# First adapters half started inside the first attention, early keys and four score banks in the second attention: a Flamingo-like decoder on one core of Trainium2

## The chip, the cores and the metric

The kernel is one program on 1 core of one Trainium2 chip. The metric is device time in microseconds (us), lower is better: the median over runs. The engines are TensorE (PE in the rows, its weight loads PEld), VectorE (DVE), ScalarE (ACT), GpSimd (POOL) and the queue of SyncE (SP), which here issues all DMAs.

## What is computed

An x of 8 batches, 128 tokens, width 256 passes four layers. Each adds a gated cross attention to a context of the same size, and then a gated feed-forward block; each of these eight stages starts from the layernorm of x.

```
x = x + tanh(g_xattn[0]) * L0_xattn(layernorm(x), ctx, ...)   # linear attention, 16 heads
x = x + tanh(g_ffn[0])   * L0_ffn(layernorm(x), ...)          # adapters: top 2 of 8, rank 16
x = x + tanh(g_xattn[1]) * L1_xattn(layernorm(x), ctx, ctx)   # 8 heads over channels
x = x + tanh(g_ffn[1])   * L1_ffn(layernorm(x), ...)          # 2 shared, 16 routed experts
...                                                           # L2, L3: the second half
```

The change touches the first three of these stages.

## The kernel before

Every tensor stays on the chip. X holds a batch as 128 tokens on the partitions by 256 widths. A batch is b (0 to 7), a group g is four batches (G = 4). Each engine has one queue of instructions, written out stage by stage, and semaphores order the engines among each other. A semaphore x_done counts the finished rows of X: a stage adds 8. All work arrays lie in two arenas (arena_f, arena_r) that the stages reuse; the eight PSUM banks are also named as four pairs, banks2[0] to banks2[3].

**Layernorm** (class Norm): for a group VectorE takes statistics (L187, L190, L193), GpSimd raises the variance to the power -0.5 (L217), VectorE scales the rows (L206). A group is one piece in stages 0 to 2.

**First attention** (l0_attention): per batch TensorE projects keys and values (L451), sums (L459), takes the numerator (L489), turns the result (L496) and projects the output (L503); ScalarE makes the exponentials; VectorE key features (L375), masks (L385), divides (L397), gates (L405) and adds to X (L409). Within the last batches VectorE already normalizes group 0 for the adapters.

**First adapters** (first_adapters): for each group TensorE turns the normalized rows (L691), ScalarE copies them out (L617), TensorE projects them (L697), one bank for a batch, VectorE adds the bias (L633), chooses the experts and weighs (L638 to L665, route), TensorE turns that (L705, L706) and projects back (L713, L714), and VectorE adds to X (L671). TensorE's queue holds rows(0) with its projection, rows(1) with its projection, outputs(0), outputs(1). VectorE's: the norm of group 1, project(0), route(0), project(1), route(1), outputs(0), the norm of group 0 for the second attention, outputs(1).

**Second attention** (l1_attention): keys come in a stacked form by DMA (L776), are rounded by ScalarE (L894), and the rests are subtracted by GpSimd (L800), two instructions per batch. Queries are rounded by ScalarE (L898), the rest by GpSimd (L805), and stacked by TensorE (L936, L937) into banks2[2], which ScalarE copies out (L903). TensorE's queue runs over steps t = 4b + i: score(b, i) (L953), four for each batch; VectorE takes the largest of each (L843); turn(b) (L959) and lowering(b) (L848) make a row, which SP writes into the stacked queries by a small DMA (L789); six steps after its score TensorE makes lowered(t) (L974), ScalarE the exponential (L908), and two steps later products (L994). VectorE divides and adds to X three batches later (L852, L856, L858). stack(b + 1) stands at i = 2. Scores 0 and 1 of a batch share banks2[2] with the stack, scores 2 and 3 share banks2[3]; a second score in a pair waits until VectorE has read the first:

```
score_slot = (0, 0, 1, 1)
...
elif i == 2:
    after(pe, lower_ready, b)
else:
    pe.wait_ge(max_ready, QUADS * b + i)
```

GpSimd's queue at the start of this stage: both norms, queries(0), keys(0), queries(1), keys(1), the clearing of the padded values (L817 to L822), and then in each batch values(b) (L811), queries(b + 2), keys(b + 2). SP issues keys(0) and keys(1) once the first attention is done, since their landing place lies in its arena.

Of the kernel before, what the change touches and what calls it, by code (L numbers as in the profile page):

```python
# [15 lines left out]
P = 128  # L16
NB = 8
D = 256
KC = D // P
G = 4  # L20
# [97 lines left out]
L1A_ARENA = 8000  # L118
HEAD_ONLY = 2984
# [23 lines left out]
class Norm:  # L143


    PIECES = {3: ((0, 1, 2, 3), (4, 5, 6), (7,))}
# [115 lines left out]
def l0_attention(m, stage):  # L262
# [183 lines left out]
    def tensor(pe):  # L446
# [96 lines left out]
def first_adapters(m, stage):  # L543
# [37 lines left out]
    proj_bank = lambda j: m.bank[j][:, 0:ER + E]  # L581
    turn_bank = lambda j: m.bank[6 + j % 2]
    out_bank = lambda j: m.bank[j][:, 0:D]
# [45 lines left out]
    def vector(dve, next_moments, next_head):  # L629
        def project(g):  # L630
            for j in range(G):
                dve.wait_ge(projected, G * g + j + 1)
                dve.tensor_tensor(proj[g][:, j, :], proj_bank(j), bias[:, :], ALU.add).then_inc(proj_ready, 1)  # L633
# [33 lines left out]
        def outputs(g):  # L667
            for j in range(G):
                b = G * g + j
                dve.wait_ge(out_ready, b + 1)  # L670
                dve.scalar_tensor_tensor(m.X[:, b, :], out_bank(j), gate, m.X[:, b, :], ALU.mult, ALU.add).then_inc(m.x_done, 1)  # L671
# [12 lines left out]

    def rows(pe, g):
        if g == 0:
            pe.wait_ge(loaded, 16 * LOADS)
# [4 lines left out]
        mm.then_inc(xt_raw, 1)  # L692
        pe.wait_ge(xt_ready, g + 1)
        for j in range(G):
            after(pe, proj_ready, G * (g - 1) + j + 1)
            for c in range(KC):
                mm = pe.matmul(proj_bank(j), xt[:, c, G * g + j, :], W[:, c, :], start=c == 0, stop=c == KC - 1)  # L697
            mm.then_inc(projected, 1)

    def tensor(pe):  # L700
        def outputs(g):
# [6 lines left out]
            pe.wait_ge(proj_ready, NB)  # L708
            for j in range(G):
                pe.wait_ge(turned_ready, 2 * (G * g + j + 1))  # L710
                if g:
                    pe.wait_ge(m.x_done, m.x_at(stage, G * (g - 1) + j + 1))
                pe.matmul(out_bank(j), hidden_t[g][:, j, :], up[:, :], start=True, stop=False)  # L713
                mm = pe.matmul(out_bank(j), weight_t[g][:, j, :], up_bias[:, :], start=False, stop=True)  # L714
                mm.then_inc(out_ready, 1)

        pe.wait_ge(m.x_done, m.x_at(stage, 0))
        rows(pe, 0)
        rows(pe, 1)
        for g in range(NG):  # L720
            outputs(g)

    return {"load": load, "moments": norm.moments, "head": head, "gpsimd": gpsimd, "scalar": scalar, "vector": vector, "tensor": tensor}


def l1_attention(m, stage):
# [17 lines left out]
    k_raw = [m.work([P, QUADS, D]) for _ in range(2)]  # L744
# [8 lines left out]
    ratio = m.work([P, D])  # L753
    sel_in, sel_ready = s("sel_in"), s("sel")
# [12 lines left out]
    score_slot = (0, 0, 1, 1)  # L767
# [5 lines left out]
    def sync(sp):  # L773
# [4 lines left out]
        sp.wait_ge(m.x_done, m.x_at(0, NB))  # L778
        keys(0)
        keys(1)  # L780
# [9 lines left out]

    def gpsimd(pool):
        norm.gpsimd(pool, 0)
        norm.gpsimd(pool, 1)

        def keys(b):
            pool.wait_ge(k_hi_ready, b + 1)
            pool.wait_ge(q_split, b + 1)
            for a in range(2):
                rows = slice(64 * a + 2 * HD, 64 * a + 3 * HD)
                pool.tensor_tensor(k_stack[b % KRING][rows, :, :], k_raw[b % 2][rows, :, :], f(k_stack[b % KRING][rows, :, :]), ALU.subtract).then_inc(k_ready, 1)  # L800
            pool.wait_ge(k_ready, 2 * b + 2)

# [10 lines left out]
        queries(0)  # L813
        keys(0)
        queries(1)
        keys(1)
# [4 lines left out]
        for e in range(2):  # L821
            pool.memset(ones_pad[:, e, HD * e:HD * e + HD], 1.0).then_inc(pads, 1)  # L822
        for b in range(NB):
            values(b)
            if b + 2 < NB:
                queries(b + 2)
                keys(b + 2)

    def head(dve):
        dve.wait_ge(sel_ready, 1)  # L830
        norm.scale(dve, 0, lambda j: m.xn_all[:, j, :])

    def vector(dve, next_moments, next_head):
        norm.vector(dve, 1, lambda j: m.xn_all[:, G + j, :])
# [4 lines left out]
        def largest(b, i):  # L839
# [3 lines left out]
            dve.reduce_max(out[:, q, :, :], by_head(score_banks[score_slot[i]]), AX_X).then_inc(max_ready, 1)  # L843
# [16 lines left out]
        for b in range(NB + 2):  # L860
# [4 lines left out]
            if b == NB:  # L865
                m.early["norm"].piece_moments(dve, 0)
            if b < NB:
# [9 lines left out]
            if b < NB:  # L877
                largest(b, 3)
        following = m.early["norm"]
# [7 lines left out]
    def scalar(act):  # L887
        act.wait_ge(sel_in, 32)
        act.activation(sel[:, :, :, :], sel_raw[:, :, :, :], ACT.Copy).then_inc(sel_ready, 1)

        def keys(b):
            act.wait_ge(k_in[b % 2], 16 * (b // 2 + 1))
            after(act, lowered, QUADS * (b - KRING + 1))
            act.activation(k_stack[b % KRING][:, :, :], k_raw[b % 2][:, :, :], ACT.Copy).then_inc(k_hi_ready, 1)  # L894

# [14 lines left out]
        keys(0)  # L910
        queries(0)
        keys(1)
        queries(1)
        stack(0)
        for t in range(STEPS + LAG):
# [7 lines left out]
            if i == 3 and b + 2 < NB:  # L923
                keys(b + 2)
# [3 lines left out]
    def tensor(pe):  # L928
        pe.wait_ge(sel_ready, 1)

        def stack(b):
            pe.wait_ge(q_split, b + 1)
            after(pe, max_ready, QUADS * (b - 1) + 2)
# [6 lines left out]
        def score(b, i):  # L940
            q = ORDER[i]
            if i == 0:
                pe.wait_ge(q_stacked, b + 1)
                pe.wait_ge(k_ready, 2 * b + 2)
            elif i == 2:
                after(pe, lower_ready, b)
            else:
                pe.wait_ge(max_ready, QUADS * b + i)
            out = by_head(score_banks[score_slot[i]])
# [12 lines left out]
        def lowered_score(t):  # L962
# [4 lines left out]
            if t == 0:  # L967
                pe.wait_ge(m.x_done, m.x_at(stage, 0))
# [45 lines left out]

    return {"load": load, "moments": norm.moments, "head": head, "sync": sync, "gpsimd": gpsimd, "scalar": scalar, "vector": vector, "tensor": tensor}
# [1480 lines left out]
```

## Time and profile before

| what | us |
|---|---|
| median of 3 runs | 482.58 (481.91 to 483.12) |
| the profiled execution, device time | 482.51 |
| its span, first to last instruction | 480.4 |

| engine | busy us | share of the span |
|---|---|---|
| TensorE | 408.3 | 85% |
| TensorE weight load | 312.0 | 65% |
| VectorE | 333.6 | 69% |
| ScalarE | 215.8 | 45% |
| GpSimd | 159.3 | 33% |

The shares are averages over eight stages. Times inside the kernel are given as us from the start of the span: the first attention ends at 62.8, the adapters at 86.4, the second attention at about 184. The profile also gives the clock that TensorE was granted, as a share of full speed.

### The profile page before, as it was taken

To read this page: it belongs to the slowest core of one execution; us is meant where nothing else is said; L and a number is where in the kernel's file an instruction comes from. 1 tells how busy PE (TensorE), PEld (TensorE's weight loads), DVE (VectorE), ACT (ScalarE), POOL (GpSimd) and SP (SyncE) were. 2 spreads that over 40 slices of the span, in tenths; PEclk is the share of its full clock that TensorE was granted. 3 is DMA by queue.
4 is the path that set the end of the run, shared out by engine and by line. 5 is a ranking of instruction groups with operands and counts; after the bars stand their busy time and mean duration, and the time that the engine had idled before them with its cause. 6 is when DMAs were issued, how large, how long until landed. Compare 5 with 4: busy or idle time off the path is not lost.

```text
span 480.4 us, 7150 instructions
## 1 busy us (share of the span) xinstructions
PE 408.3 (85%) x2608; PEld 312.0 (65%) x2608; DVE 333.6 (69%) x695; ACT 215.8 (45%) x364; POOL 159.3 (33%) x152
## 2 busy tenths in 40 slices
PE   3999769259999896899999998998898988995656
PEld 1556547146555445787799996887786776775444
DVE  2734877874789895615776678767758377589996
ACT  2442014215777563534666664675553242331512
POOL 0100110596567311123444454456634000201700
PEclk9999899655999999999999999999999999998979
DMA  7900020012112020011333352224200000000002
GB/s 246 295 0 3 0 89 1 0 46 88 46 48 82 32 68 0 23 34 56 87 89 96 103 188 67 85 69 132 70 9 5 1 0 2 0 1 0 0 1 89
DMA packets 16098, 27.00 MB, mean 56 GB/s; under 512 B 2432, under 2 KB 7104, under 8 KB 16064
## 3 DMA queue, kind: packets, MB, share of 16 engines
q1 hardware_dynamic: 16064, 26.55, 18.2%
q8 instruction: 21, 0.34, 0.3%
q14 instruction: 13, 0.11, 0.1%
HBM read 25.43 MB, written 1.05 MB: 55 GB/s over the span
## 4 chain that ended last, share of the span: by engine, by line
PE 46%; DVE 31%; issue 8%; ACT 8%; DMA 3%; POOL 2%; SPq 1%; DVEq 0%; ACTq 0%
PE banks L1059 6%; PE banks L1061 6%; PE banks L1060 6%; DVE arena_f L1302 5%; PE banks L451 3%; PE banks L994 3%; PE banks L472 3%; DVE xn_all L206 2%; PE banks L1638 2%; ACT arena_r L1249 2%; DVE arena_f L843 2%; DVE xn_all L1047 2%; DMA arena_r<-arena_r 2%; PE banks L953 2%; DVE stats L187 2%
## 5 line engine op out<-in xcount | busy, mean ns | idle before, releaser
L1179 POOL TENSOR_TENSOR arena_r<-arena_f,arena_r 128x512 fp32r<-128x512 f32 x47 | 63.6, 1353 | 95.1 <-ACT arena_r L1197 95.0
L1305 DVE TENSOR_TENSOR arena_r<-arena_f,arena_r 128x512 fp32r<-128x512 f32 x44 | 46.5, 1056 | 33.5 <-ACT arena_r L1249 33.5
L1059 PE MATMUL banks<-xt_hi,arena_r 128*128 128x512 f32 x148 | 63.5, 429 | 6.3 <-DVE xt_lo L253 2.7
L1059 PE MATMUL banks<-arena_r 128*128 128x256 f32 x200 | 57.4, 287 | 7.1 <-DVE arena_r L1305 5.3
L1061 PE MATMUL banks<-xt_hi,arena_r 128*128 128x512 f32 x148 | 59.2, 400 | 0.0
L1060 PE MATMUL banks<-xt_lo,arena_r 128*128 128x512 f32 x148 | 59.0, 399 | 0.0
L1061 PE MATMUL banks<-arena_r 128*128 128x256 f32 x200 | 56.4, 282 | 0.0
L1060 PE MATMUL banks<-arena_r 128*128 128x256 f32 x200 | 56.4, 282 | 0.0
L843 DVE TENSOR_REDUCE arena_f<-banks 128x4 f32<-128x1024 f32 x32 | 38.6, 1215 | 17.4 <-PE banks L953 17.2
L1302 DVE TENSOR_TENSOR arena_f<-arena_f 128x512 f32<-128x512 f32 x44 | 38.3, 871 | 16.7 <-ACT arena_f L1244 16.7
L1059 PEld LDWEIGHTS banks<-arena_r 128*128 128x128 f32 x200 | 38.0, 190 | 11.9 <-DVE arena_r L1305 8.4
L1249 ACT ACTIVATE arena_r<-arena_f 128x512 fp32r<-128x512 f32 x44 | 27.6, 626 | 37.1 <-DVE arena_f L1302 37.1
L908 ACT ACTIVATE arena_f<-banks 128x1024 f32<-128x1024 f32 x32 | 32.8, 1026 | 24.7 <-PE banks L974 24.4
L800 POOL TENSOR_TENSOR arena_r<-arena_f,arena_r 16x1024 fp32r<-16x1024 f32 x16 | 37.8, 2360 | 16.7 <-ACT arena_r L894 15.7
L217 POOL TENSOR_TENSOR rstd<-veps,const 128x4 f32<-128x4 f32 (+2 forms) x9 | 8.6, 953 | 96.4 <-DVE veps L193 96.4
L1060 PEld LDWEIGHTS banks<-arena_r 128*128 128x128 f32 x200 | 38.1, 190 | 1.6
L1061 PEld LDWEIGHTS banks<-arena_r 128*128 128x128 f32 x200 | 38.1, 191 | 0.0
L1059 PEld LDWEIGHTS banks<-xt_hi,arena_r 128*128 128x128 f32 x148 | 28.3, 192 | 14.8 <-DVE xt_lo L253 3.4
L1197 ACT ACTIVATE arena_r<-arena_f 128x512 fp32r<-128x512 f32 x47 | 29.5, 628 | 14.6 <-PE banks L1061 14.6
L994 PE MATMUL banks<-arena_f 128*32 128x256 f32 x512 | 35.2, 396 | 0.0
L1061 PEld LDWEIGHTS banks<-xt_hi,arena_r 128*128 128x128 f32 x148 | 28.2, 191 | 6.7
L1041 POOL TENSOR_TENSOR group_rstd<-group_veps,const 128x4 f32<-128x4 f32 x8 | 10.2, 1276 | 67.1 <-DVE group_veps L1036 67.1
(252 smaller groups left out, 827.0 us busy)
## 6 DMA issues: line engine op xcount, KB each, us to landing
arena_f<-in_l1f_w SPq DMA_DIRECT2D x47, 256.0 KB, 2.6
arena_f<-in_l1a_k SPq DMA_DIRECT2D x8, 512.0 KB, 3.6
arena_f<-in_l2f_w SPq DMA_DIRECT2D x6, 384.0 KB, 3.4
CT<-in_ctx_t SPq DMA_DIRECT2D x2, 512.0 KB, 6.4
X<-in_x SPq DMA_DIRECT2D x2, 512.0 KB, 8.4
CN<-in_ctx SPq DMA_DIRECT2D x1, 1024.0 KB, 12.3
out_x<-X SPq DMA_DIRECT2D x4, 256.0 KB, 2.2
arena_f<-in_l0a_w SPq DMA_DIRECT2D x1, 768.0 KB, 9.1
```

What stands on the lines that cost most here:

```text
L800: pool.tensor_tensor(k_stack[b % KRING][rows, :, :], k_raw[b % 2][rows, :, :], f(k_stack[b % KRING][rows, :, :]), ALU.subtract).then_inc(k ...
L843: dve.reduce_max(out[:, q, :, :], by_head(score_banks[score_slot[i]]), AX_X).then_inc(max_ready, 1)
L908: act.activation(probs[:, t % PB, :, :, :], by_head(lowered_banks(t)), ACT.Exp, scale=0.25).then_inc(exp_ready, 1)
L994: mm = pe.matmul(bank[2 * HD * r:2 * HD * (r + 1), kind * D:(kind + 1) * D], lhs, probs[:, t % PB, a, c, :], start=half == 0 and kind == 0 ...
L1059: pe.matmul(out, ll, rh, start=start, stop=False, skip_group_check=True)
L1060: pe.matmul(out, lh, rl, start=False, stop=False, skip_group_check=True)
L1061: return pe.matmul(out, lh, rh, start=False, stop=stop, skip_group_check=True)
L1179: pool.tensor_tensor(self.w_lo[load % self.PARTS][:, :], self.w[load % self.WRING][:, :], f(self.w_hi[load % self.PARTS][:, :]), ALU.subtr ...
L1197: act.activation(self.w_hi[load % self.PARTS][:, :], self.w[load % self.WRING][:, :], ACT.Copy).then_inc(self.w_hi_ready, 1)
L1249: act.activation(self.quarter(self.h_hi, i), self.quarter(self.gated, i), ACT.Copy).then_inc(self.h_hi_ready, 1)
L1302: dve.tensor_tensor(self.quarter(self.gated, i), self.quarter(self.hidden, i), self.spread[n][:, self.side(g), :], ALU.mult).then_inc(self ...
L1305: dve.tensor_tensor(self.quarter(self.h_lo, i), self.quarter(self.gated, i), f(self.quarter(self.h_hi, i)), ALU.subtract).then_inc(self.h_ ...
```

## The change

- **Adapters, TensorE.** rows(g) is split in rows (turning) and project_rows. Those of group 0 leave the adapters: rows(0) is queued in the first attention ahead of its output(7), project_rows(0) behind it.
- **Adapters, banks.** A bank holds two batches instead of one, in the projection and in the output; group g has banks 2g and 2g + 1. VectorE adds the bias, and adds to X, two batches at a time. Waits of the output for the other group's bank fall away.
- **Adapters, VectorE.** project(0) moves ahead of the scaling of group 1. The norm of the second attention's group 0 is cut in pieces, batch 0 and batches 1 to 3: statistics of batch 0 behind the first pair of outputs, its scaling, then statistics and scaling of 1 to 3, all ahead of the outputs of group 1.
- **The norm of group 1 of the second attention** moves into that attention: statistics at the end of batch 1, GpSimd's power behind its keys_low(3), scaling in batch 2 between lowering(1) and the second maximum.
- **Early keys.** The landing place of the keys moves behind the first attention's arena; SP loads keys(0) and keys(1) right behind the loads of the start. ScalarE rounds them inside the first attention's queue, behind gates(0, 1) and behind keys(4), the selectors at its end; GpSimd subtracts both (keys_low) behind the first attention's norms.
- **GpSimd.** The clearing and values(0) to values(2) go ahead of the second attention's norms, as soon as the first attention is done.
- **Score banks.** In batches 0 and 1 the scores also use banks2[0] and banks2[1], so batch 0 has four pairs; its scores wait for no maximum, score 2 for the adapters' last rows of X.

```
-    PIECES = {3: ((0, 1, 2, 3), (4, 5, 6), (7,))}
+    PIECES = {2: ((0,), (1, 2, 3), (4, 5, 6, 7)), 3: ((0, 1, 2, 3), (4, 5, 6), (7,))}
...
         for g in range(NG):
             norm.gpsimd(pool, g)
+        pool.wait_ge(norm.rstd, norm.piece_at(NG - 1))
+        for b in range(2):
+            m.early["keys_low"](pool, b)
...
         gates(0, 1)
+        m.early["keys_high"](act, 0)
...
+            if b == 0:
+                m.early["keys_high"](act, 1)
+        m.early["selectors"](act)
...
+        m.early["adapter_rows"](pe, 0)
         output(NB - 1)
+        m.early["adapter_project"](pe, 0)
...
-    proj_bank = lambda j: m.bank[j][:, 0:ER + E]
+    pair_bank = lambda g, q: m.bank[2 * g + q]
+    half = lambda g, j, n: pair_bank(g, j // 2)[:, j % 2 * D:j % 2 * D + n]
...
         norm.moments(dve, 1)
-        norm.scale(dve, 1, lambda j: xn[1][:, j, :])
         dve.wait_ge(loaded, 16 * LOADS)
         project(0)
+        norm.scale(dve, 1, lambda j: xn[1][:, j, :])
         route(0)
         project(1)
         route(1)
-        outputs(0)
-        next_moments(dve, 0)
+        outputs(0, 0)
+        queries_norm.piece_moments(dve, 0)
+        outputs(0, 1)
         next_head(dve)
-        outputs(1)
+        queries_norm.piece_scale(dve, 0, query_rows)
+        queries_norm.piece_moments(dve, 1)
+        queries_norm.piece_scale(dve, 1, query_rows)
+        for q in range(G // 2):
+            outputs(1, q)
...
-    score_slot = (0, 0, 1, 1)
+    usual, first_places = (2, 2, 3, 3), {0: (2, 3, 0, 1), 1: (2, 1, 3, 3)}
+    score_bank = lambda b, i: m.banks2[first_places.get(b, usual)[i]]
+    kept_by_stack = lambda b: 1 if b in first_places else 2
...
-        sp.wait_ge(m.x_done, m.x_at(0, NB))
-        keys(0)
-        keys(1)
+        for b in range(2):
+            keys(b)
...
+    def keys_low(pool, b):
+        pool.wait_ge(k_hi_ready, b + 1)
+        for a in range(2):
+            rows = slice(64 * a + 2 * HD, 64 * a + 3 * HD)
+            pool.tensor_tensor(k_stack[b % KRING][rows, :, :], k_raw[b % 2][rows, :, :], f(k_stack[b % KRING][rows, :, :]), ALU.subtract).then_inc(k_ready, 1)
+        pool.wait_ge(k_ready, 2 * b + 2)
...
+        pool.wait_ge(m.x_done, m.x_at(0, NB))
...
+        for b in range(RING):
+            values(b)
+        norm.piece_gpsimd(pool, 0)
+        queries(0)
+        norm.piece_gpsimd(pool, 1)
+        queries(1)
         for b in range(NB):
-            values(b)
+            if b >= RING:
+                values(b)
             if b + 2 < NB:
                 queries(b + 2)
-                keys(b + 2)
+                pool.wait_ge(q_split, b + 3)
+                keys_low(pool, b + 2)
+            if b == 1:
+                norm.gpsimd(pool, 1)
...
-        norm.vector(dve, 1, lambda j: m.xn_all[:, G + j, :])
...
+            if b == 2:
+                norm.scale(dve, 1, lambda j: m.xn_all[:, G + j, :])
...
+            if b == 1:
+                norm.moments(dve, 1)
```

## Rows read from the trace of the kernel before

**Rows 1.** The page: granted clock of TensorE in 40 slices of 12 us.

```profile
PEclk9999899655999999999999999999999999998979
```

**Rows 2.** The chain that ended last, in order of time: start, us, what.

```profile
61.17 1.15 PE banks L503 x4
...
70.59 3.73 PE banks L697 x16
...
89.94 6.52 DVE xn_all L206 x4
...
124.95 0.41 DVE arena_r L848
...
133.68 0.41 DVE arena_r L848
```

**Rows 3.** Timeline of VectorE, 30 to 166: start, us, engine, line, shapes.

```profile
30.64 0.42 DVE L375 SCALAR_TENSOR_TENSOR arena_f<-arena_f 128x256 f32<-128x256 f32 x1 [1.99 <-ACT arena_f L330]
...
66.33 2.01 DVE L206 TENSOR_SCALAR arena_f<-X,mv,rstd 128x256 f32<-128x256 f32 x4 [1.12 <-POOL rstd L217]
...
78.25 1.65 DVE L671 SCALAR_TENSOR_TENSOR X<-banks,tg,X 128x256 f32<-128x256 f32 x4
79.82 1.39 DVE L187 BATCH_NORM_STATS2 stats<-X 128x6 f32<-128x256 f32 x4
81.25 0.83 DVE L190 BATCH_NORM_AGGREGATE mv<-stats 128x2 f32<-128x6 f32 x4
...
96.57 1.23 DVE L843 TENSOR_REDUCE arena_f<-banks 128x4 f32<-128x1024 f32 x1
98.69 2.36 DVE L843 TENSOR_REDUCE arena_f<-banks 128x4 f32<-128x1024 f32 x2 [0.89 <-PE banks L953]
102.87 2.41 DVE L843 TENSOR_REDUCE arena_f<-banks 128x4 f32<-128x1024 f32 x2 [1.83 <-PE banks L953]
105.19 0.40 DVE L848 TENSOR_SCALAR arena_r<-banks 8x256 fp32r<-8x256 f32 x1
...
165.21 1.13 DVE L858 SCALAR_TENSOR_TENSOR X<-arena_f,X 128x256 f32<-128x256 f32 x1
```

**Rows 4.** Timeline of TensorE, 90 to 120.

```profile
90.76 0.55 PE L936 MATMUL banks<-xt_hi,l1a_sel 128*128 128x256 f32 x1 [6.43 <-POOL xt_lo L805]
...
95.66 0.80 PE L953 MATMUL banks<-arena_r 48*128 48x256 f32 x4 [2.85 <-POOL arena_r L800]
...
119.44 0.39 PE L936 MATMUL banks<-xt_hi,l1a_sel 128*128 128x256 f32 x1
```

**Rows 5.** Timeline of GpSimd, 66 to 165.

```profile
66.24 0.98 POOL L601 MEMSET arena_f<- 128x512 f32 x2
...
90.75 4.75 POOL L800 TENSOR_TENSOR arena_r<-arena_f,arena_r 16x1024 fp32r<-16x1024 f32 x2
...
101.38 1.46 POOL L819 MEMSET arena_f<- 128x512 f32 x3
...
114.25 4.79 POOL L800 TENSOR_TENSOR arena_r<-arena_f,arena_r 16x1024 fp32r<-16x1024 f32 x2 [3.72 <-ACT arena_r L894]
...
164.79 1.28 POOL L1179 TENSOR_TENSOR arena_r<-arena_f,arena_r 128x512 fp32r<-128x512 f32 x1 [0.76 <-ACT arena_r L1197]
```

**Rows 6.** Timeline of ScalarE, 28 to 121.

```profile
28.01 1.02 ACT L336 ACTIVATE arena_f<-banks 128x1024 f32<-128x1024 f32 x1 [1.25 <-PE banks L467]
...
92.84 1.02 ACT L903 ACTIVATE arena_r<-banks 128x1024 fp32r<-128x1024 f32 x1 [7.24 <-PE banks L937]
...
120.70 1.02 ACT L903 ACTIVATE arena_r<-banks 128x1024 fp32r<-128x1024 f32 x1
```

**Rows 7.** DMA issues: KB each, us from issue to landing.

```profile
arena_f<-in_l1a_k SPq DMA_DIRECT2D x8, 512.0 KB, 3.6
...
CN<-in_ctx SPq DMA_DIRECT2D x1, 1024.0 KB, 12.3
```

**Rows 8.** Timeline of SP's queue: the last load of the start.

```profile
19.45 0.43 SPq L1915 DMA_DIRECT2D l3f_up<-in_l3f_up  x1
```

More of the change, by code:

```diff
@@ L118 @@
 L1A_ARENA = 8000
+L0A_END = 16009
 HEAD_ONLY = 2984
@@ L692, in rows, with project_rows @@
         mm.then_inc(xt_raw, 1)
+    def project_rows(pe, g):
+        if g == 0:
+            pe.wait_ge(loaded, 16 * LOADS)
         pe.wait_ge(xt_ready, g + 1)
         for j in range(G):
-            after(pe, proj_ready, G * (g - 1) + j + 1)
             for c in range(KC):
-                mm = pe.matmul(proj_bank(j), xt[:, c, G * g + j, :], W[:, c, :], start=c == 0, stop=c == KC - 1)
+                mm = pe.matmul(half(g, j, ER + E), xt[:, c, G * g + j, :], W[:, c, :], start=c == 0 and j % 2 == 0, stop=c == KC - 1, skip_group_check=True)
             mm.then_inc(projected, 1)
@@ L707, in outputs @@
                 mm.then_inc(turned, 1)
-            pe.wait_ge(proj_ready, NB)
             for j in range(G):
                 pe.wait_ge(turned_ready, 2 * (G * g + j + 1))
[L711 to L714, printed above, removed]
+                pe.matmul(half(g, j, D), hidden_t[g][:, j, :], up[:, :], start=j % 2 == 0, stop=False, skip_group_check=True)
+                mm = pe.matmul(half(g, j, D), weight_t[g][:, j, :], up_bias[:, :], start=False, stop=True, skip_group_check=True)
                 mm.then_inc(out_ready, 1)
         pe.wait_ge(m.x_done, m.x_at(stage, 0))
-        rows(pe, 0)
         rows(pe, 1)
+        project_rows(pe, 1)
         for g in range(NG):
             outputs(g)
+    m.early.update(adapter_rows=rows, adapter_project=project_rows)
     return {"load": load, "moments": norm.moments, "head": head, "gpsimd": gpsimd, "scalar": scalar, "vector": vector, "tensor": tensor}
@@ L753, in l1_attention @@
     ratio = m.work([P, D])
+    assert m.used["f"] >= L0A_END
+    k_raw = [m.work([P, QUADS, D]) for _ in range(2)]
     sel_in, sel_ready = s("sel_in"), s("sel")
@@ L789, in sync, with keys_high, selectors @@
                 sp.dma_start(f(q_stack[b % RING][row:row + 1, :, :]), f(lower[b % 2][4 * a:4 * a + 4, :])).then_inc(row_in, 16)
-    def gpsimd(pool):
[L792 to L801, printed above, removed]
+    def keys_low(pool, b):
[4 more added lines that the diff above has]
+        pool.wait_ge(k_ready, 2 * b + 2)
+    def keys_high(act, b):
+        act.wait_ge(k_in[b % 2], 16 * (b // 2 + 1))
+        after(act, lowered, QUADS * (b - KRING + 1))
+        act.activation(k_stack[b % KRING][:, :, :], k_raw[b % 2][:, :, :], ACT.Copy).then_inc(k_hi_ready, 1)
+    def selectors(act):
+        act.wait_ge(sel_in, 32)
+        act.activation(sel[:, :, :, :], sel_raw[:, :, :, :], ACT.Copy).then_inc(sel_ready, 1)
+    def gpsimd(pool):
         def queries(b):
@@ L887, in scalar @@
     def scalar(act):
[L888 to L894, printed above, removed]
         def queries(b):
@@ L923, in scalar @@
             if i == 3 and b + 2 < NB:
-                keys(b + 2)
+                keys_high(act, b + 2)
             if b == NB - 1 and i < 3:
@@ L932, in stack @@
             pe.wait_ge(q_split, b + 1)
-            after(pe, max_ready, QUADS * (b - 1) + 2)
+            after(pe, max_ready, QUADS * (b - 1) + kept_by_stack(b - 1))
             for q in range(QUADS):
@@ L944, in score @@
                 pe.wait_ge(k_ready, 2 * b + 2)
+            elif b == 0:
+                if i == 2:
+                    pe.wait_ge(m.x_done, m.x_at(stage, 0))
             elif i == 2:
-                after(pe, lower_ready, b)
+                pe.wait_ge(lower_ready, b)
+            elif b == 1 and i == 1:
+                pe.wait_ge(max_ready, QUADS)
             else:
                 pe.wait_ge(max_ready, QUADS * b + i)
-            out = by_head(score_banks[score_slot[i]])
+            out = by_head(score_bank(b, i))
             for c in range(KC):
@@ L1013, in tensor @@
                 products(*divmod(t - LAG - 2, 2))
+    m.early.update(keys_low=keys_low, keys_high=keys_high, selectors=selectors, queries_norm=norm)
     return {"load": load, "moments": norm.moments, "head": head, "sync": sync, "gpsimd": gpsimd, "scalar": scalar, "vector": vector, "tensor": tensor}
```

33 lines of the change are left out of this document (11 added, 22 removed).

## The prediction

> **What bounds the kernel now.** I read the page first, then the chain in order of time, then the timelines of single engines between 60 and 125 us. The page's clock row is near full except for three slices, 84 to 120 us, where TensorE was granted half [rows 1]. There, and in the adapters ahead of it, TensorE is not what the end waits for: engines hand single results to each other. The chain shows three pieces of that [rows 2]: the output of the first attention at 61.17, the projection of adapter group 1 at 70.59, and 6.52 us in which VectorE scales four rows. The same four instructions need about 1.3 us when nothing disturbs them (the four adapter ones took 2.01 with one of them disturbed [rows 3]). The reason is in GpSimd's rows: two L800 of 2.4 us each ran from 90.75 to 95.5, and VectorE's scaling advanced only between them [rows 5]. TensorE waited for the same two: its first score started at 95.66, 2.85 us late by GpSimd [rows 4]. From the lowering at 124.95 on the second attention goes in a fixed step, 124.95 to 133.68, 8.73 us a batch [rows 2], bound by a loop of TensorE, VectorE and a small DMA. The diff leaves that loop as it is, and the later stages hang on this one by semaphores alone. So I work out by how much lowering(2) moves from 124.95; the rest of the kernel should shift by as much.
>
> **Part 1, the first attention.** Early keys: SP is through with the loads of the start at 19.9 us [rows 8]; a load of keys lands 3.6 us after its issue in the middle of the kernel, and the slowest load of the start took 12.3 [rows 7]. I expect the first between the two, near 25. ScalarE needs it at 26.8, where it idles 1.25 us ahead of L336 at 28.01 [rows 6]; a copy of 1.02 us, as L336's own, fits. The second copy falls in a later gap of ScalarE. What waits behind either is the copy of turned rows and the exponentials of keys, which TensorE needs later. I take 0; without that cover each costs up to 1.0. GpSimd's two keys_low are 2 x 4.75 = 9.5 us [rows 5], about 28 to 37.5, on an engine with nothing else to do. But VectorE's L375 at 30.64 reads two SBUF operands [rows 3], and such an instruction was held once: L858 at 165.21 took 1.13 us [rows 3] while L1179 ran from 164.79 on GpSimd [rows 5]. Here it could be held to the end of an L800, up to 2.4 us. TensorE has other work queued for most of that; I take 0, bound 0 to 2 (TensorE's queue can't cover it all).
>
> By a rule of the Trainium skill (SBUF — State Buffer, "Who interferes with whom") a VectorE instruction with two SBUF inputs contends with a GpSimd instruction that reads SBUF, and the one that starts second waits for the whole of the other. The trace agrees: 1.13 us for L858. By the rule L375 waits for one L800 and the sum would be up to 2 us worse; by the row alone, nothing.
>
> rows(0): eight transposes of 128 columns go in front of output(7). They fill the wait for L405 and run over it slightly: +0.13, bound 0 to 0.9. project_rows(0) lies behind that output and waits for ScalarE's copy of 1.0; all of it is done while VectorE takes the statistics of group 1.
>
> **Part 2, the adapters.** What is saved first is project(0): it now runs on VectorE in the 1.12 us wait for GpSimd ahead of L206 [rows 3], and its 0.9 us leave the place behind. But the path of this stage is not there: it goes from the scaled rows of group 1 over transposes, copy and projection on TensorE (70.59 + 3.73 [rows 2]) to project(1). So this gains 0. Against it: GpSimd no longer rests. With the first attention done it clears right behind L601: 1.46 us for three memsets [rows 5], 0.3 of small ones, then 1.6 of copies for values(0 to 2). L206 at 66.33 was held by L601, 1.0 us instead of 0.4, and the next three went free. Now each of the three meets another memset of 0.49: +1.5 us on this path. Bounds: 0 (VectorE gets through at once) and 3.4 (the whole burst goes ahead). Taken +1.5, since in the 6.52 us piece VectorE advanced one instruction for each of GpSimd's. The paired instructions are worth +0.1 at the last one (two batches to wait for) and less elsewhere. Running sum +0.13 + 1.5 + 0.1 = +1.7: route(1) ends at 78.25 + 1.7 = 80.0, and TensorE ends its outputs at 84.3 (90.76 less the 6.43 of idleness [rows 4]) + 1.5 = 85.8.
>
> **Part 3, the handover.** Before, from the last statistics of stage 2's group 0 the sequence was: outputs(1), norm of group 1, 6.52 us of scaling, first maximum at 96.57 [rows 3]. Now VectorE does outputs(0, 0) to 80.7, statistics of batch 0 (a quarter of 1.39 [rows 3] + two small steps, about 0.75), then waits for GpSimd's power, 1.12 us as ahead of L206 at 66.33 [rows 3], with outputs(0, 1) in that time, and has scaled batch 0 by 83.0; ScalarE and GpSimd split the query by 84.7. TensorE is busy until 85.8 and then finds stack(0) ready. Stack to copy took 1.26 us at full clock (119.44 to 120.70 [rows 4, 6]) and 2.08 at half (90.76 to 92.84 [rows 4, 6]); now it comes straight behind dense work, so full: copy 87.1 to 88.1, first score, first maximum at 88.7. Keys are there. VectorE itself: statistics of batches 1 to 3 to 84.9, wait to 86.0, scaling (undisturbed) to 87.0, two paired outputs (1.65 before as four, L671 [rows 3]) to 88.6: just in time. First maximum 96.57 - 88.7 = 7.9 us earlier.
>
> **Part 4, batch 0.** Before, from the first maximum to lowering(0) 105.19 - 96.57 = 8.6 us, with VectorE idle 0.89 and 1.83 [rows 3]. With four pairs of banks the scores don't wait, and VectorE runs five maxima of about 1.18: 5.9 us, lowering(0) at 94.6. That is 2.7 more; 10.6 us earlier.
>
> **Part 5, batches 1 and 2, where some is given back.** The norm of group 1 now lies here. From lowering(0) to lowering(2) it was 124.95 - 105.19 = 19.8 us. GpSimd's keys_low(3) began at 114.25 and took 4.79 [rows 5], so it ended 13.9 us behind lowering(0); ahead of it are ScalarE's copy and a load of keys, which hang on lowering(0) as before. Now the power (1.0) follows it, and VectorE, standing at scale, waits: to +14.9, scaling 1.4 to +16.3, the second maximum of batch 2 to +17.5. The statistics of batch 1 (2.4 us, 1.39 of them L187) end before that wait and cost nothing. Behind VectorE's wait is stack(3) on TensorE, which needs that maximum. It ran at 119.44 [rows 4], +14.25. So it is 3.3 us late, and lowering(2) with it, as 5.5 us of full-clock work lie between. Bounds: TensorE at full clock all along lets keys_low(3) begin 1.1 earlier: 2.2 lost; half clock until lowering(2) adds 0.8 for the stack and as much for each two products: 6.5 lost. I take 3.3.
>
> **Sum.** 10.6 - 3.3 = 7.3 us earlier, against the profiled execution's 482.51 us (its span 480.4 and 2.1 around it), which lies 0.07 under the median of 482.58: **475.3 us**.
>
> **Rivals.**
> (a) The forecast, most of the way: gain 5 to 10.5, chance 0.70.
> (b) Half clock lingers, or GpSimd's burst holds VectorE longer: the second attention from 88 to 117 runs as before at half clock (3.2 more lost), and the scaling in the adapters waits the whole burst (1.9 more). 475.3 + 5.1 = 480.4; gain 1.5 to 5. For it: three slices at half, though TensorE had begun its work again in the first of them [rows 1, 4]; and it now rests some 4 us between the two projections. Chance 0.17.
> (c) More gain: the burst holds nothing (1.5), the clock stays full (1.1), and the projection of group 1, 3.73 us at half clock [rows 2], takes half of that, of which 1.2 count until VectorE's route(0) is in the way. 482.5 - 7.3 - 3.8 = 471.4. Chance 0.08.
> (d) The other side: ScalarE stands at keys_high(0) in the first attention until the load lands, with the copy of rows(1) and all exponentials behind it. Beyond 28 us each us of lateness costs one. It cancels the gain from landing at 35, and at 37 the kernel takes 484.3. Against it: an issue near 20 would need 15 us, and the slowest took 12.3 with a full queue ahead [rows 7]. Chance 0.03.
> (e) No change to speak of: the wait in batch 2 eats it all, since keys_low(3) hangs on a load of keys behind SP's row DMA and could come 4 us later still: 482. Chance 0.02.
>
> **How the numbers follow.** A measurement of this kernel tells about 0.3%, 1.4 us, from no change. Cases (a), (b), (c) are faster by more: 0.95, of which I move 0.02 to no change, for the low end of (b). Range: from (c), 471.3, to the greater part of (b), 479.6.
>
> **What would show it.** In the changed profile: L894 near 27 and L800 at 28 to 37 with TensorE's first attention still ending near 62.9; L206 of the adapters at about 3.5 us instead of 2.01; L206 on xn_all near 0.4 each; first maximum near 88.7, lowering(0) near 94.6, VectorE idle some 3 us ahead of L206 in batch 2 for L217; lowering(2) near 117.7; then 8.73 a batch and everything behind shifted alike. I am wrong if the first maximum comes after 92, if the wait in batch 2 is over 6 us, or if the first attention ends after 64.

## The result, and the profile after

The changed kernel takes 480.03 us (478.22 to 480.85, 5 runs) against 482.32 (481.71 to 483.12) for the kernel before: a ratio of 0.9949, interval 0.9925 to 0.9974. Run again beside the first experiments it took 478.98, ratio 0.993 (0.9907 to 0.9954). So it is faster by about 2.5 to 3.5 us: a small gain, and clear of the interval both times. 475.3 was forecast, with a range of 471.3 to 479.6; the sign is right, the gain is a third to less than a half of the 7.3 us forecast. The executions of the changed kernel spread from 476.7 to 480.9 us, and the two fastest (476.7 and 476.8) have the highest mean granted clock, 0.950 against 0.934 to 0.942 in the others.

The page of the changed kernel, granted clock in slices of 11.9 us, to be read against [rows 1]. Part of the half clock has moved to the left: 60 to 84 us now reads 7 and 7 where it read 9 and 9, and the slice behind them 8 where it read 6.

```profile
PEclk9999977855999998999999999999999999998979
```

Its chain, in order of time (start, us, what). These answer to [rows 2]:

```profile
62.04 0.88 PE banks L511 x4
...
70.57 1.95 PE banks L706 x8
72.55 1.03 ACT arena_f L627
73.62 3.99 PE banks L715 x16
...
104.85 1.32 DVE stats L188 x4
107.07 1.48 DVE veps L194
108.59 2.35 POOL arena_r L813
111.01 1.02 POOL rstd L218
112.05 1.83 DVE xn_all L207 x4
113.88 1.15 DVE arena_f L871
115.17 0.55 PE banks L958
...
122.42 0.41 DVE arena_r L876
...
131.16 0.41 DVE arena_r L876
```

The 6.52 us of scaling are gone. In their place stands a new piece, 104.8 to 115: the norm of group 1, with GpSimd's keys_low(3) (L813) and the power (L218) on the path. From 122.42 to 131.16 it is 8.74 us a batch, as before.

VectorE's timeline of the changed kernel, against [rows 3]:

```profile
31.07 2.27 DVE L383 SCALAR_TENSOR_TENSOR arena_f<-arena_f 128x256 f32<-128x256 f32 x1 [1.99 <-ACT arena_f L334]
...
62.94 0.48 DVE L417 SCALAR_TENSOR_TENSOR X<-banks,arena_f,X 128x256 f32<-128x256 f32 x1 [1.40 <-PE banks L511]
...
66.93 3.50 DVE L207 TENSOR_SCALAR arena_f<-X,mv,rstd 128x256 f32<-128x256 f32 x4 [0.40 <-POOL rstd L218]
...
77.72 0.44 DVE L644 TENSOR_TENSOR arena_f<-banks,l0f_bias 128x272 f32<-128x272 f32 x1 [1.37 <-PE banks L715]
...
81.79 0.74 DVE L681 SCALAR_TENSOR_TENSOR X<-banks,tg,X 128x512 f32<-128x512 f32 x1
...
90.54 3.49 DVE L871 TENSOR_REDUCE arena_f<-banks 128x4 f32<-128x1024 f32 x3 [0.72 <-PE banks L980]
94.73 2.41 DVE L871 TENSOR_REDUCE arena_f<-banks 128x4 f32<-128x1024 f32 x2 [0.70 <-PE banks L980]
97.06 0.40 DVE L876 TENSOR_SCALAR arena_r<-banks 8x256 fp32r<-8x256 f32 x1
...
107.07 1.47 DVE L194 TENSOR_SCALAR veps<-mv 128x4 f32<-128x4 f32 x1
...
112.05 1.83 DVE L207 TENSOR_SCALAR xn_all<-X,mv,rstd 128x256 f32<-128x256 f32 x4 [2.06 <-POOL rstd L218]
```

TensorE's timeline of the changed kernel. The reader is to see the 5.24 us of rest behind the early projection, and what the transposes and the projection that follow it cost:

```profile
63.24 2.09 PE L715 MATMUL banks<-l0f_w,arena_f 128*128 128x136 f32 x16 [0.34 <-ACT arena_f L627]
70.57 1.94 PE L706 MATMUL banks<-const,arena_f 128*128 128x128 f32 x8 [5.24 <-DVE arena_f L207]
73.62 3.99 PE L715 MATMUL banks<-l0f_w,arena_f 128*128 128x136 f32 x16 [1.11 <-ACT arena_f L627]
```

GpSimd's timeline of the changed kernel: early keys, the burst, and keys_low(3) with the power behind it.

```profile
28.28 9.66 POOL L813 TENSOR_TENSOR arena_r<-arena_f,arena_r 16x1024 fp32r<-16x1024 f32 x4 [7.01 <-ACT arena_r L819]
...
67.86 1.45 POOL L839 MEMSET arena_f<- 128x512 f32 x3
69.38 0.16 POOL L842 MEMSET arena_f<- 128x16 f32 x2
69.48 1.82 POOL L834 COPY arena_f<-CT 128x128 f32<-128x128 f32 x6
...
106.17 4.76 POOL L813 TENSOR_TENSOR arena_r<-arena_f,arena_r 16x1024 fp32r<-16x1024 f32 x2 [4.48 <-ACT arena_r L819]
111.01 1.01 POOL L218 TENSOR_TENSOR rstd<-veps,const 128x4 f32<-128x4 f32 x1
```

The stretches of the changed kernel: us; busy us and count of TensorE, its weight loads, VectorE, ScalarE, GpSimd; then the granted clock. 0.50 is 1.2 of the two levels 1.2 and 2.4 GHz.

```profile
64.00:68.00 4.00, 1.33 (x12) 1.13 (x10) 3.43 (x11) 0.00 (x0) 2.11 (x5) 0.99 0.00 0
68.00:72.00 4.00, 1.43 (x7) 1.46 (x8) 3.93 (x19) 0.00 (x0) 3.24 (x11) 0.50 0.01 4
72.00:76.00 4.00, 2.89 (x13) 2.49 (x12) 1.95 (x11) 1.14 (x2) 0.00 (x0) 0.50 0.00 0
...
80.00:88.00 8.00, 7.61 (x41) 6.34 (x40) 6.50 (x23) 1.96 (x10) 2.15 (x3) 1.00 0.00 0
88.00:92.00 4.00, 1.88 (x20) 1.50 (x19) 3.27 (x7) 1.57 (x3) 1.48 (x2) 0.98 0.00 0
92.00:100.00 8.00, 5.60 (x26) 3.76 (x26) 7.03 (x7) 2.27 (x3) 3.81 (x2) 0.50 0.01 3
100.00:108.00 8.00, 7.80 (x46) 4.89 (x46) 4.20 (x10) 5.05 (x5) 3.44 (x3) 0.50 0.25 66
108.00:118.00 10.00, 7.16 (x53) 4.63 (x53) 6.08 (x9) 3.22 (x4) 4.60 (x4) 0.50 0.17 53
```

Before, TensorE was at half from about 71 to 74 and from 88 to 118. Now it is from 68 to 78 and from 92 to 119.

**The account by stretches.** Five marks on VectorE divide the place of the change: the start of the last L417 (the first attention's last row; L409 before), the first output of the adapters (L681; L671), the first maximum (L871; L843), lowering(0) and lowering(2) (L876; L848). All in us, from the profiled executions; "last row" is a time from the start, the others are lengths.

| kernel | last row | A: to first output | B: to first maximum | C: to lowering(0) | D: to lowering(2) | lowering(2) at | median us |
|---|---|---|---|---|---|---|---|
| before | 62.34 | 15.9 | 18.3 | 8.6 | 19.8 | 124.95 | 482.3 |
| forecast | 62.5 | 17.5 | 8.7 | 5.9 | 23.1 | 117.7 | 475.3 |
| after | 62.94 | 18.9 | 8.8 | 6.5 | 25.4 | 122.42 | 480.0 |
| e0, after again | 63.40 | 18.9 | 8.8 | 6.5 | 25.3 | 122.83 | 479.0 |
| e1, burst late | 61.62 | 16.7 | 8.7 | 5.8 | 23.6 | 116.46 | 474.4 |
| e2, filler | 62.07 | 16.0 | 8.6 | 5.7 | 24.9 | 117.27 | 476.3 |
| e3, norm early | 62.21 | 18.9 | 8.6 | 6.5 | 19.0 | 115.23 | 472.7 |
| e4, norm whole | 61.53 | 18.0 | 13.4 | 6.5 | 19.8 | 119.22 | 476.6 |
| e5, rows back | 62.68 | 18.2 | 8.7 | 5.9 | 23.6 | 118.97 | 476.9 |
| e6, banks back | 61.78 | 18.3 | 8.8 | 8.6 | 23.6 | 121.06 | 479.8 |
| e7, e1 and e3 | 62.45 | 17.6 | 8.7 | 5.8 | 20.0 | 114.57 | 472.2 |
| e8, e7 and filler | 61.67 | 14.5 | 8.6 | 6.3 | 19.4 | 110.50 | 469.0 |
| e9, e8 and four more | 61.99 | 14.5 | 8.6 | 5.7 | 17.5 | 108.23 | 467.7 |
| e10, keys late | 63.07 | 18.3 | 14.2 | 6.5 | 23.6 | 125.68 | 483.8 |
| e11, e3 and filler | 61.60 | 15.7 | 8.6 | 5.7 | 19.2 | 110.85 | 469.8 |

The last row comes anywhere from 61.5 to 63.4, though the code of the first attention is another in before, e5 and e10 alone, and from lowering(2) to the end of the span it takes 354.2 to 357.4 us. The clock goes with the first of these. From 56 to 60 us TensorE was granted 0.57 to 0.74 in seven of the fourteen profiles (before, after, e0, e3, e5, e7, e10), whose last row starts at 62.2 to 63.4, and 1.00 in the other seven, whose last row starts at 61.5 to 62.1. So up to 1.9 us of a mark, nearly the size of the whole gain, can be the clock of one execution and not the edit.

A is not firm either. after, e0, e3, e4 and e6 have the same code up to the first output of the adapters, and A is 18.9, 18.9, 18.9, 18.0 and 18.3: VectorE's scaling is held to 3.50 to 3.63 us in the first three and to 2.94 in the last two. e1 and e7 are also the same up to there, with A 16.7 and 17.6. A difference in A of less than 1 us between two profiles is therefore not put down to an edit below. B and C repeat within 0.1 us where the code and the clock are the same.

### The profile page after: what moved, and what is told of

Same layout as the page of the kernel before. It is cut to its first block, busy times and chain, and to the rows that moved or that the text cites. A ratio compares the mean times of both kernels' runs of the same rounds, so it can differ in the third digit from the quotient of the medians.

```text
span 477.8 us, 7147 instructions
## 1 busy us (share of the span) xinstructions
PE 410.5 (86%) x2608; PEld 313.4 (66%) x2608; DVE 333.0 (70%) x688; ACT 215.9 (45%) x364; POOL 160.0 (33%) x153
## 3 DMA queue, kind: packets, MB, share of 16 engines
q1 hardware_dynamic: 16064, 26.55, 18.2%
## 4 chain that ended last, share of the span: by engine, by line
PE 47%; DVE 29%; issue 9%; ACT 8%; DMA 3%; POOL 2%; SPq 1%; DVEq 0%; ACTq 0%; POOLq 0%
PE banks L1085 6%; PE banks L1087 6%; PE banks L1086 6%; DVE arena_f L1328 5%; PE banks L459 4%; PE banks L480 3%; PE banks L1019 2%; PE banks L1664 2%; ACT arena_r L1275 2%; DVE arena_f L871 2%; DVE xn_all L1073 2%; DMA arena_r<-arena_r 2%; DVE group_stats L1057 2%; PE banks L1798 2%; PE banks L980 1%
## 5 line engine op out<-in xcount | busy, mean ns | idle before, releaser
L1328 DVE TENSOR_TENSOR arena_f<-arena_f 128x512 f32<-128x512 f32 x44 | 38.3, 870 | 16.7 <-ACT arena_f L1270 16.7
L813 POOL TENSOR_TENSOR arena_r<-arena_f,arena_r 16x1024 fp32r<-16x1024 f32 x16 | 37.8, 2360 | 33.4 <-ACT arena_r L819 32.8
L871 DVE TENSOR_REDUCE arena_f<-banks 128x4 f32<-128x1024 f32 x32 | 38.4, 1212 | 14.3 <-PE banks L980 14.2
L1019 PE MATMUL banks<-arena_f 128*32 128x256 f32 x512 | 36.5, 408 | 0.0
L218 POOL TENSOR_TENSOR rstd<-veps,const 128x4 f32<-128x4 f32 (+2 forms) x10 | 9.0, 899 | 72.7 <-DVE veps L194 72.6
## 6 DMA issues: line engine op xcount, KB each, us to landing
CN<-in_ctx SPq DMA_DIRECT2D x1, 1024.0 KB, 11.3
```

The lines of the kernel that those rows point to most:

```text
L871: dve.reduce_max(out[:, q, :, :], by_head(score_bank(b, i)), AX_X).then_inc(max_ready, 1)
L1019: mm = pe.matmul(bank[2 * HD * r:2 * HD * (r + 1), kind * D:(kind + 1) * D], lhs, probs[:, t % PB, a, c, :], start=half == 0 and kind == 0 ...
L1328: dve.tensor_tensor(self.quarter(self.gated, i), self.quarter(self.hidden, i), self.spread[n][:, self.side(g), :], ALU.mult).then_inc(self ...
```

## The experiments

Each is the changed kernel with one edit (e7, e8, e9 and e11 join several), timed beside the kernel before; ratios are to that.

**e0, the changed kernel once more.**

> The changed kernel again, beside the other three, so that they are compared on one chip. 480.0 us; scaling of group 1 in the adapters 3.5 us, lowering(2) near 122.4. All theories expect the same.

478.98 us, ratio 0.993 (0.9907 to 0.9954). A to D repeat within 0.1 us: the lost pieces are no accident of one profile.

**e1, GpSimd's burst later.** It is needed for the first product only.

```
         norm.piece_gpsimd(pool, 1)
         queries(1)
+        pool.wait_ge(m.x_done, m.x_at(0, NB))
+        # memsets of ones_pad and v_pad, values(0 to 2), moved here from ahead of piece 0
```

> GpSimd's clearing and values(0 to 2) moved behind queries(1). Theory A (GpSimd's burst holds VectorE's scaling, and TensorE's clock falls as a consequence of the longer idleness): scaling of group 1 in the adapters back from 3.50 to about 2.0 us, everything behind 1.5 us earlier, and if the clock falls later too up to 2.7 us earlier: 477.3 to 478.5. Theory B (the clock falls because the projection of group 0 now lies early, whatever GpSimd does): 1.5 us at most, 478.5, half clock still from 68 to 78. Rival C: the burst at its new place holds keys_low(2) and is paid there: no gain, 480.

474.40 us, ratio 0.9852 (0.9821 to 0.9883). The scaling in the adapters is back at 2.01 us:

```profile
65.62 2.01 DVE L207 TENSOR_SCALAR arena_f<-X,mv,rstd 128x256 f32<-128x256 f32 x4 [0.39 <-POOL rstd L218]
```

That is the 1.5 of theory A, exactly. A is 2.1 shorter, as TensorE's transposes of group 1 now come at 67.8, still at full clock (1.06 us for eight instead of 1.94), while the projection is again at half (4.00 us). The transposes' 0.9 us are not sure: in e7, with the same code up to here, they take 1.94 again. C and D are shorter by 0.7 and 1.8. D's share is all clock, which comes back ahead of stack(3) instead of behind it. stack(3) starts as far behind lowering(0) as in the changed kernel (110.97 - 92.85 = 18.1 us), but from there to lowering(2) it takes 5.5 us instead of 7.25:

```profile
110.97 0.36 PE L958 MATMUL banks<-xt_hi,l1a_sel 128*128 128x256 f32 x1 [1.21 <-DVE arena_f L871]
```

Altogether that is more than either theory gave; another 1.3 us of this profile is its earlier last row, which the edit does not touch. Rival C, a collision at the new place, is out: B is the same, and keys_low(2) starts 0.9 us ahead of lowering(0) in both kernels (91.91 here, 96.11 in the changed kernel).

**e2, TensorE kept busy.** Six extra matmuls where it rests; their output is never read.

```
         m.early["adapter_project"](pe, 0)
+        for n in range(6):
+            pe.matmul(m.bank[2][:, :], m.ident, m.CT[:, 0, 0:G, :], start=True, stop=True)
```

> Six extra matmuls of 128x512 into an unused bank behind project_rows(0), so that TensorE works from 65 to 70 us instead of resting; they add nothing to the result. Theory A and B (the half clock from 68 to 78 us is what made project(1) late): clock full there, transposes 1.9 to 1.1 us, projection 4.0 to 2.1, project(1) 1.5 to 2.5 us earlier, 477.5 to 478.5. Rival D: the clock does not hang on this idleness, or VectorE's route(0) is in the way: 480 or later by what the filler holds up.

476.29 us, ratio 0.9874 (0.985 to 0.9899). In TensorE's timeline of e2 the same transposes and projection now read:

```profile
69.70 1.06 PE L709 MATMUL banks<-const,arena_f 128*128 128x128 f32 x8
71.88 2.12 PE L718 MATMUL banks<-l0f_w,arena_f 128*128 128x136 f32 x16 [1.11 <-ACT arena_f L630]
```

A is 16.0, 2.8 us less, though VectorE's scaling is still held (3.50 us). 0.9 come from the transposes, 1.9 from the projection. So the half clock is the larger loss of A, and with TensorE's rest filled it does not come. Of the projection's 1.9, the kernel before already paid 1.6 (3.73 us at [rows 2] against 2.12 here). D is hardly touched (24.9): the clock falls again in batch 0.

**e3, the norm of group 1 earlier.** VectorE sat idle for 3.90 us ahead of the last maximum of batch 1; the statistics go there, the power ahead of keys_low(3).

```
+            if b == 1:
+                norm.moments(dve, 1)
             if b < NB:
                 largest(b, 3)
             if b == 1:
-                norm.moments(dve, 1)
+                norm.scale(dve, 1, lambda j: m.xn_all[:, G + j, :])
...
-            if b == 2:
-                norm.scale(dve, 1, lambda j: m.xn_all[:, G + j, :])
...
+                if b == 1:
+                    norm.gpsimd(pool, 1)
+                    pool.wait_ge(norm.rstd, norm.piece_at(2))
                 keys_low(pool, b + 2)
```

> Statistics of group 1 of the second attention ahead of the last maximum of batch 1, GpSimd's power ahead of keys_low(3), scaling right behind that maximum. Theory (the power behind keys_low(3) holds VectorE, and with it stack(3), 3.9 us): VectorE's wait ahead of the scaling vanishes, lowering(0) to lowering(2) from 25.4 to 21.0 to 22.5, total 476 to 477.5. Rival: half clock is the cause of most of the 25.4, and stack(3) comes at most 1 us earlier: 479 to 480. Rival: the scaling meets keys_low(3) on GpSimd and is held as it was in the kernel before (6.5 us for four): 481 or more.

472.66 us, ratio 0.9802 (0.9776 to 0.9828). VectorE's timeline of e3:

```profile
98.78 1.39 DVE L188 BATCH_NORM_STATS2 stats<-X 128x6 f32<-128x256 f32 x4
...
101.08 0.17 DVE L194 TENSOR_SCALAR veps<-mv 128x4 f32<-128x4 f32 x1
102.77 1.23 DVE L872 TENSOR_REDUCE arena_f<-banks 128x4 f32<-128x1024 f32 x1 [1.52 <-PE banks L981]
103.91 1.37 DVE L207 TENSOR_SCALAR xn_all<-X,mv,rstd 128x256 f32<-128x256 f32 x4
```

And stack(3) on TensorE:

```profile
109.72 0.39 PE L959 MATMUL banks<-xt_hi,l1a_sel 128*128 128x256 f32 x1
```

Nothing waits for the power, scaling is undisturbed at 1.37, and keys_low(3) starts right behind it at 105.31, so the two don't meet. D is 19.0 instead of 25.4. Of the 6.3 us, 4.6 are stack(3), which comes 13.5 us behind lowering(0) here, 18.1 in the changed kernel and 14.25 in the kernel before. The other 1.7 are the clock, back at full when stack(3) runs: 5.5 us from there to lowering(2) instead of 7.25. This one placement costs more than the whole change gained.

**e4, the norm of group 1 whole, where it was before** (norm.vector(dve, 1) at the head of the second attention, GpSimd's power behind queries(1), the pieces in batches 1 and 2 taken out).

> The norm of group 1 of the second attention back ahead of its first maximum, where the kernel before had it (statistics, power, scaling at once). Theory (moved into batches 1 and 2 it costs 3.9 us of waiting there and more by the clock; ahead of the first maximum it costs its own 2.4 + 1.1 + 1.4 = 4.9 us, less what TensorE and ScalarE need for the first score anyway, about 2): first maximum 3 us later than in the changed kernel, lowering(0) to lowering(2) 4 to 5 us shorter, total 478 to 479, slightly faster than the changed kernel. Rival (the move was a gain as meant): 481 to 483.

476.64 us, ratio 0.9879 (0.9857 to 0.9901): faster than the changed kernel. B grows by 4.6, D shrinks by 5.5: 3.8 of that are stack(3) (14.3 us behind lowering(0)), 1.7 the clock behind it. So the stretches that the edit touches explain 0.9 us of the gain; the last row and A, which it does not touch, are 1.4 and 0.8 shorter in this profile. What is shown is that the move gained nothing.

**e5, the turning and projection of group 0 back** in the adapters' queue (the two early calls taken out, rows(0) and project_rows(0) ahead of rows(1)).

> Turning and projection of adapter group 0 back in the adapters' queue of TensorE, behind the first attention; all else as changed. Theory (TensorE's early work opens an idle stretch of 5 us, in which its clock falls, for a project(0) that is not on the path): the last row of the first attention 0.3 us earlier, idleness ahead of the turning of group 1 shorter by 1 us, clock maybe full later by a few us; total 477.5 to 479.5. Rival (the move gains since project(0) runs in VectorE's wait; undone, VectorE's 0.8 us lie before the scaling): 480.5 to 481.

476.92 us, ratio 0.9901 (0.9881 to 0.992), against 0.9949 and 0.993 for the changed kernel in its two measurements; the interval just meets that of the second. TensorE's timeline of e5, the transposes and projection of group 1:

```profile
70.23 1.12 PE L704 MATMUL banks<-const,arena_f 128*128 128x128 f32 x8 [2.61 <-DVE arena_f L207]
72.47 4.00 PE L713 MATMUL banks<-l0f_w,arena_f 128*128 128x136 f32 x16 [1.11 <-ACT arena_f L625]
```

TensorE rests 2.61 us instead of 5.24, and the transposes are at full clock, but the projection is at half as in the changed kernel. So the early work costs the 0.9 us of the transposes; the half clock of the projection comes without it too. VectorE's scaling starts 1.1 us later, but most of GpSimd's burst has passed by then and it takes 2.09 us; A is 0.7 shorter, within what A varies without an edit. D is 1.8 shorter by the clock alone (stack(3) again at 18.1 us). The edit that gives the change its name gained nothing; undone, the kernel is if anything faster.

**e6, the score banks back** (first_places empty, and the waits as before).

> Scores of batches 0 and 1 back in two pairs of banks. Theory (four pairs save VectorE's idleness in batch 0, 2.7 us): first maximum to lowering(0) from 6.5 back to 8.6 us, total 2 us later than the changed kernel, 481 to 482. Rival (the wait in batch 2 hangs on the keys and takes up what batch 0 loses): same as the changed kernel, 479 to 480.

479.75 us, ratio 0.9952 (0.9935 to 0.997). C is 2.1 longer, as expected, and D 1.8 shorter, so that the total doesn't separate from the changed kernel's. D's gain is all clock, as in e1 and e5 (23.6 in all three): stack(3) stands 18.1 us behind lowering(0) as in the changed kernel, and lowering(2) 5.5 behind it instead of 7.25. The total does not decide between theory and rival; the stretches do. C loses what the theory said, and the wait in batch 2 does not take it up.

**e7, e1 and e3 together.**

> Burst of GpSimd behind queries(1) and the early norm of group 1 together. If the two losses are separate they add: 4.6 + 6.3 us off the changed kernel, 468 to 470. Rival: the burst at its later place collides with the early power of group 1 or with keys_low(2), and a part is lost: 471 to 473.

472.20 us, ratio 0.9785 (0.9762 to 0.9808), against 0.9802 for e3 alone: they do not add. No collision as in the rival shows: the power starts 5.2 us behind lowering(0) in e3 and here. Both had bought the same return of the clock ahead of stack(3), 1.7 us that count once. It also comes later here, 13.6 us behind lowering(0) instead of 11.3, and D is 20.0 against 19.0. A is 17.6, not 16.7, and the last row is not as early as in e1.

**e8, e7 and four extra matmuls in the adapters.**

> GpSimd's burst late, the norm of group 1 early, and four extra matmuls of 128x512 behind project_rows(0), which add nothing to the result. Theory (the half clock in the adapters is worth what is left there): from the last row of the first attention to the first output 14.5 to 15 us (17.6 with burst and norm alone, 16.0 with the filler alone), total 469 to 470. Rival (VectorE's route(0) is then in the way): 16 us and 471.

468.97 us, ratio 0.9716 (0.9692 to 0.9739). A is 14.5: with burst away and clock full the adapters are at last 1.4 us shorter than before.

**e9, four more extra matmuls in the second attention** (one behind stack(0), one ahead of stack(1), two ahead of the first lowered score).

> The same and four more extra matmuls in the second attention: one behind stack(0), one ahead of stack(1), two ahead of the first lowered score, where TensorE waits. Theory (half clock from batch 0 to batch 2 costs time there): clock full from 88 on, lowering(0) to lowering(2) from 20.0 to 16.5 to 18 us, total 466.5 to 468.5. Rival (these batches are bound by VectorE, GpSimd's keys and the row DMA, the clock hardly counts): 20 us, same total as without the four, or 0.5 to 1 us more by what they hold up.

467.66 us, ratio 0.9694 (0.9673 to 0.9714). The stretches of e9, same columns:

```profile
64.00:72.00 8.00, 6.57 (x34) 4.09 (x33) 6.40 (x35) 1.14 (x2) 1.94 (x3) 1.00 0.00 0
88.00:96.00 8.00, 6.06 (x40) 3.51 (x38) 7.73 (x16) 3.54 (x5) 5.46 (x4) 1.00 0.21 67
96.00:104.00 8.00, 6.34 (x73) 3.82 (x74) 6.34 (x9) 5.68 (x8) 6.31 (x4) 1.00 0.21 64
```

The clock stays full from the start to 168 us and D is 17.5: with TensorE busy these batches lose nothing to the clock. The total is 1.3 us lower than e8's, with overlapping intervals: not shown. lowering(2) comes 2.3 us earlier than in e8, but from there to the end this profile takes 357.4 us and e8's 355.2, so that the two spans are 465.6 and 465.7. By the median it is the fastest kernel of the study, 3% under the kernel before.

**e10, the rounding and subtraction of keys(0) and keys(1) back** at the start of the second attention; the loads stay early.

> Rounding and subtraction of keys(0) and keys(1) back at the start of the second attention (the loads stay early); all else as changed. Theory (the early keys carry the gain of the handover): first output to first maximum from 8.7 to 12.5 to 14 us, as 4.75 us of keys_low(0) stand ahead of the first score; total 484 to 486, slower than the kernel before. Rival (the gain comes from the split norm, and the keys are hidden anyway): 480 to 481.

483.81 us, ratio 1.0041 (1.0022 to 1.0061): slower than the kernel before. B is 14.2 instead of 8.8. VectorE's three scalings meet the two L807 again:

```profile
87.50 5.76 DVE L207 TENSOR_SCALAR xn_all<-X,mv,rstd 128x256 f32<-128x256 f32 x3 [0.98 <-POOL rstd L218]
...
87.55 4.75 POOL L807 TENSOR_TENSOR arena_r<-arena_f,arena_r 16x1024 fp32r<-16x1024 f32 x2
```

Without the early keys the whole change loses. They carry it: 3.8 and 4.8 us in the medians against the changed kernel's two.

**e11, e3 with six extra matmuls.**

> The early norm of group 1 and the filler of six matmuls, GpSimd's burst where the change has it. If the filler's 2.9 us and the norm's 6.3 us are separate: 469.5 to 470.5, with the first output 16.0 us behind the last row of the first attention and lowering(0) to lowering(2) at 19. Rival (both save the same half clock): 472.

469.79 us, ratio 0.9731 (0.9711 to 0.9751): 15.7 and 19.2, near what was expected. The filler's gain and the early norm's are separate.

## Why the prediction was wrong

By mark lowering(2) was to come at 117.7 and came at 122.42, 4.7 us late: 0.4 in the last row, 1.4 in A, 0.6 in C and 2.3 in D. What failed is the clock at which the sum let TensorE work: the adapters (part 2) as in the kernel before, and batches 0 to 2 (parts 4 and 5) at full. Step by step:

- **The handover, part 3, was right to 0.1 us** (8.7 forecast, 8.75 measured): no wait for keys, scaling undisturbed, stack(0) at once behind dense matmuls. e10 confirms what carries it.
- **The first attention, part 1.** The keys landed in time: ScalarE copied them at 27.1 without a wait. L383 was held, 2.27 us instead of 0.42 [rows 3], up to the bound, and TensorE did not feel it (the pieces of its queue behind it keep their distances). The Trainium skill's rule on the shared ports (SBUF — State Buffer, "Who interferes with whom") was the better guide to the instruction, and the zero taken for TensorE's cover was the better guide to the time. The last row came 0.6 later than before, but 0.4 of that stand already ahead of the early keys (ScalarE's L350 at 24.85, L346 before at 24.42), and in other kernels with the same queue it came earlier than before.
- **GpSimd's burst in the adapters**, the term of 1.5 us with bounds 0 and 3.4, was right: 3.50 us, and 2.01 in e1 (2.94 in e4, e6 and e11, so 0.9 to 1.6 by profile).
- **The failed step, first part: the clock in the adapters.** I took over the 3.73 us of the projection as they stood and gave the transposes nothing. The edit itself lengthens TensorE's rest: its work is drawn ahead, VectorE's scaling is held (2.61 us in e5 without the early work, 3.76 in e1 with the burst away, 5.24 with both). TensorE was granted half from 68 to 78, and needed 0.9 more for the transposes and 0.3 more for the projection; the rest of the 1.4 us by which A missed are small steps. e2 shows what the half clock costs there in all: with the rest filled A is 2.8 shorter. I named a lingering half clock in rival (b), with a chance of 0.17. That its 480.4 us is what came is luck: it had 1.9 for a burst that holds VectorE longer, which did not come, nothing for the adapters' half clock, and 3.2 for the second attention, where C and D missed by 2.9.
- **Batch 0**, 5.9 forecast, 6.5 measured: at half clock stack(1) and scores leave VectorE waiting 0.72 and 0.70 us. At full clock (e2, e9) it is 5.7.
- **The failed step, second part: the norm of group 1 in batches 1 and 2.** Forecast 3.3 lost, measured 25.4 - 19.8 = 5.6, within the bounds of 2.2 and 6.5. The wait was as worked out, stack(3) 3.9 late instead of 3.3, as scaling met L828 of GpSimd and took 1.83 instead of 1.4. The other 1.7 is half clock behind it: stack(3) to lowering(2) took 7.25 us, which I had taken at full clock, 5.5. e1, e5 and e6 keep the wait, with stack(3) at 18.1 us, but have full clock from there on, and take 5.5; so this share is the clock's and not the wait's.
- **The range.** The two parts of the failed step and batch 0 are mostly one cause, the half clock: 0.9 + 0.3 + 0.6 + 1.7 = 3.5 of the 4.7 us. I had priced it once as a rival and left it out of the likeliest case, though the row of the clock stood first in my own reading. The range was also drawn too short for that rival: it ends at 479.6, under the 480.4 that (b) itself gives. And none of my three signs of being wrong came (first maximum at 90.54, VectorE's wait 2.06 us, last row done at 63.4), as none of them looked at the clock.
- **project(0)** was costed at no gain; e5 agrees that its move gained nothing.

What stays open: why the clock comes back ahead of stack(3) in e1, e5 and e6 and behind it in the changed kernel, with nearly the same work, and why the projection of group 1 falls to half clock in the kernel before and in e5, where TensorE rested only 1.19 and 2.61 us ahead of the transposes; how much of the totals of e1, e4 and e5 is such luck of the clock and not the edit; and whether e9 beats e8.

## What to carry to other kernels

Moving work ahead on TensorE can open a rest behind it, here 5.24 us. If the moved work was not on the path, the only effect on the end may be the clock: look at what rests afterwards, and at the clock of the next dense stretch, before counting a gain. A norm, or any small chain over three engines, belongs where its engine already waits and ahead of the long instruction in the other engine's queue: the same norm cost 5.6 us behind keys_low(3), 1.7 of them by the clock, and nothing ahead of it (e3). And keep GpSimd's bulk away from VectorE's scaling instructions: apart, the scaling took 1.5 us less in the adapters (e1) and 4.7 less at the second attention's start (1.06 us for three in the changed kernel, 5.76 in e10). Before putting a difference of 1 or 2 us down to an edit, see whether the two profiles had the same clock in code that the edit does not touch.

## What the runs showed of the hardware that I had not expected

Work with no use can pay: four to six matmuls of 128x512 into an unread bank took about 3 us off (2.7 to 3.7 in e2, 3.2 in e8 against e7, 2.9 in e11 against e3), and the granted clock in the adapters stayed at 1.00 where it had been 0.50. And a tiny VectorE instruction is held as a large one is: L194 on 128x4 took 1.47 us instead of 0.17 while L813 ran on GpSimd.
